# Cross attention and an expert feed-forward layer: the down projection with its split weight halves side by side, the folds split straight from PSUM

## The edit

In the down product of all but the last batch entry the weight operand now holds the upper half of the 64 columns beside their lower half, instead of one half written twice. Each of the two 128-row parts of the contraction is one matmul with the lower half of `z` and one with its upper half: four matmuls and not six, and the lower-times-lower product is now included. PSUM then holds, on partitions 0 to 63, the product with the upper weights, and on 64 to 127 that with the lower weights. ScalarE adds the bias to the second part (`h_low`), VectorE adds the two parts (`h_sum`), ScalarE makes the two upper copies from that sum (`relu`), and VectorE makes the lower one with the relu in the same instruction (`h_lo`).

The folds are split straight from PSUM, without the sum on VectorE. The biases of the eight experts are split into an upper and a lower row themselves, and go as rows R+2 and R+3 into `ub`; the rows of ones in `hb` grow from two to four, so the contraction of the expert's second operand grows from 66 to 68 rows.

The written order of the steps is changed on all four compute engines, mainly: the folds come earlier, `base(0)` and `base(1)` later, `scores(7)` and `project_v(7)` ahead of the first `expert`.

```diff
-        row_bias = sb("row_bias", [P, E, D])
+        bias_hl = [sb(f"bias{h}", [E, D], f32r) for h in (HI, LO)]
-        u_f = sb("u_f", [P, 2, 2, D])
-        dsel = sb("dsel", [P, 2, 2, KD, 2, R], f32r)
-        h_f = sb("h_f", [P, HD, S])
+        dsel = sb("dsel", [P, 2, KD, 2, R], f32r)
+        h_b = sb("h_b", [R, 2, S])
+        h_f = sb("h_f", [R, 2, S])
...
-            sp.wait_ge(q["bias8_ok"], 1)
-            sp.dma_start(row_bias[R:R + 1, :, :], bias8[:, :]).then_inc(q["bias_ok"], 16)
...
+            sp.wait_ge(q["bias_hi"], 1)
+            sp.wait_ge(q["bias_lo"], 1)
+            for h in (HI, LO):
+                sp.dma_start(raw(ub[R + 2 + h:R + 3 + h, :, :]), raw(bias_hl[h][:, :])).then_inc(q["bias_ok"], 16)
             sp.wait_ge(q["u_hi"], E // 2)
             sp.wait_ge(q["u_lo"], E // 2)
             sp.dma_start(raw(ub[R + 1:R + 2, :, :]), raw(ua[R:R + 1, :, :])).then_inc(q["u_row"], 16)
...
                 if b < B - 1:
-                    src = raw(dws[:, bass.ds(e, 1), :, :, :]).rearrange("p e h k (a r) -> p (e h k) a r", a=1)
-                    dst = dsel[:, b % 2, :, :, :, :].rearrange("p h k a r -> p (h k) a r")
-                    a.activation(dst, src.broadcast_to((P, 2 * KD, 2, R)), ACT.Copy).then_inc(q["dsel_ok"], 1)
+                    src = raw(dws[:, bass.ds(e, 1), :, :, :]).rearrange("p e h k r -> p (e h) k r")
+                    dst = dsel[:, b % 2, :, :, :].rearrange("p k h r -> p h k r")
+                    a.activation(dst, src, ACT.Copy).then_inc(q["dsel_ok"], 1)
...
-            def relu(b, e):
+            def h_low(b, e):
 
                 act.wait_ge(q["h_ready"], b + 1)
+                if b >= 2:
+                    act.wait_ge(q["h_sum"], b - 1)
+                a.activation(h_b[:, b % 2, :], h_ps[b][R:2 * R, :], ACT.Identity,
+                             bias=bd_sb[R:2 * R, bass.ds(e, 1)]).then_inc(q["h_bias"], 1)
+
+            def relu(b):
+
+                act.wait_ge(q["h_sum"], b + 1)
                 if b >= HD:
-                    act.wait_ge(q["h_lo"], b - HD + 1)
                     act.wait_ge(q["y_ready"], b - HD + 1)
-                bias = bd_sb[:, bass.ds(e, 1)]
-                a.activation(ha[:, b % HD, :], h_ps[b], ACT.Relu, bias=bias).then_inc(q["h_hi"], 1)
-                a.activation(h_f[R:2 * R, b % HD, :], h_ps[b][R:2 * R, :], ACT.Relu,
-                             bias=bd_sb[R:2 * R, bass.ds(e, 1)]).then_inc(q["relu_ok"], 1)
-                a.activation(hb[0:R, b % HD, :], h_ps[b][0:R, :], ACT.Relu,
-                             bias=bd_sb[0:R, bass.ds(e, 1)]).then_inc(q["hb_ok"], 1)
+                a.activation(ha[0:R, b % HD, :], h_f[:, b % 2, :], ACT.Relu).then_inc(q["h_hi"], 1)
+                a.activation(hb[0:R, b % HD, :], h_f[:, b % 2, :], ACT.Relu).then_inc(q["hb_ok"], 1)
...
             def u_hi(j):
-                act.wait_ge(q["u_sum"], j + 1)
-                copy_hi(ua[0:R + 1, 2 * j:2 * j + 2, :], u_f[0:R + 1, j % 2, :, :], q["u_hi"])
+                act.wait_ge(q["u_ready"], j + 1)
+                bank = fold_bank[j][0:R + 1, :].rearrange("p (e d) -> p e d", e=2)
+                copy_hi(ua[0:R + 1, 2 * j:2 * j + 2, :], bank, q["u_hi"])
...
+            def h_sum(b):
+
+                dve.wait_ge(q["h_bias"], b + 1)
...
+                v.tensor_tensor(h_f[:, b % 2, :], h_ps[b][0:R, :], h_b[:, b % 2, :], ALU.add).then_inc(q["h_sum"], 1)
+
             def h_lo(b):
 
-                dve.wait_ge(q["relu_ok"], b + 1)
                 dve.wait_ge(q["h_hi"], b + 1)
-                sub_lo(ha[R:2 * R, b % HD, :], h_f[R:2 * R, b % HD, :], ha[R:2 * R, b % HD, :], q["h_lo"])
...
+                v.scalar_tensor_tensor(out=ha[R:2 * R, b % HD, :], in0=h_f[:, b % 2, :], scalar=0.0,
+                                       in1=raw(ha[0:R, b % HD, :]), op0=ALU.max, op1=ALU.subtract).then_inc(q["h_lo"], 1)
...
-            def fold_sum(j):
...
-                v.tensor_tensor(u_f[0:R + 1, j % 2, :, :], bank, row_bias[0:R + 1, 2 * j:2 * j + 2, :], ALU.add).then_inc(q["u_sum"], 1)
-
             def fold_lo(j):
                 dve.wait_ge(q["u_hi"], j + 1)
-                sub_lo(ub[0:R + 1, 2 * j:2 * j + 2, :], u_f[0:R + 1, j % 2, :, :], ua[0:R + 1, 2 * j:2 * j + 2, :], q["u_lo"])
+                bank = fold_bank[j][0:R + 1, :].rearrange("p (e d) -> p e d", e=2)
+                sub_lo(ub[0:R + 1, 2 * j:2 * j + 2, :], bank, ua[0:R + 1, 2 * j:2 * j + 2, :], q["u_lo"])
...
                 elif b >= 1:
-                    pe.wait_ge(q["hb_ok"], b)
+                    pe.wait_ge(q["h_sum"], b)
                 for k in range(KD):
...
-                        last = mm_split(h_ps[b], [dsel[:, b % 2, h, k, :, :].rearrange("p a r -> p (a r)") for h in (HI, LO)],
-                                        [zs[:, b % DEEP, h, k, :] for h in (HI, LO)], k == 0, k == KD - 1)
+                        weights = dsel[:, b % 2, k, :, :].rearrange("p h r -> p (h r)")
+                        for h in (LO, HI):
+                            last = mm(h_ps[b], weights, zs[:, b % DEEP, h, k, :], k == 0 and h == LO, k == KD - 1 and h == HI)
```

More of the change, by code:

```diff
@@ L134, in xattn_ffn_program @@
         pick = sb("pick", [2, len(groups), 8], u32)
-        dsel = sb("dsel", [P, 2, 2, KD, 2, R], f32r)
-        h_f = sb("h_f", [P, HD, S])
+        dsel = sb("dsel", [P, 2, KD, 2, R], f32r)
+        h_b = sb("h_b", [R, 2, S])
+        h_f = sb("h_f", [R, 2, S])
+        h_last = sb("h_last", [P, S])
         ha = sb("ha", [P, HD, S], f32r)
@@ L166, in xattn_ffn_program @@
         stored = sem("stored")
-        names = ("warm_ok id0 id_ok mask0 mask_ok pow_ok ones_ok hone_ok bd_ok bias0 bias8_ok bias_ok "
+        names = ("warm_ok id0 id_ok mask0 mask_ok pow_ok ones_ok hone_ok bd_ok bias8_ok bias_hi bias_lo bias_ok "
                  "wq_summed wqc_ok mc_ready mc_f0 mc_f1 mc_hi mc_lo wv_hi wv_lo wb_hi wb_lo dw_hi dw_lo "
-                 "sg2_ok iv_ok muiv_ok tab_ok lossc_ready lossc_ok u_ready u_sum u_hi u_lo u_row u_twice "
+                 "sg2_ok iv_ok muiv_ok tab_ok lossc_ready lossc_ok u_ready u_hi u_lo u_row u_twice "
                  "x_hi x1_lo x_lo c_hi c1_lo c_lo t_ready t_f_ok t_hi t_lo v_ready v_hi v_lo st1_ok mom1_ok var1_ok rs1_ok "
@@ L174, in xattn_ffn_program @@
                  "var2_ok negm_ok rs2_ok z_ok z_ready z_hi z_sq z_lo l_ready nloss_ok best_ok pick_ok dsel_ok base_ok "
-                 "h_ready h_hi relu_ok hb_ok h_lo y_ready fin_ok").split()
+                 "h_ready h_bias h_sum h_hi relu_ok hb_ok h_lo y_ready fin_ok").split()
         q = {n: sem(n) for n in names}
@@ L290, in normalize, with bias_low @@
                                     ALU.add, ALU.mult).then_inc(q["z_ok"], 1)
+            def bias_low():
+                pool.wait_ge(q["bias_hi"], 1)
+                sub_lo(bias_hl[LO][:, :], bias8[:, :], bias_hl[HI][:, :], q["bias_lo"])
             def wb_lo():
@@ L306, in _ @@
                             pattern=[[-1, P]], channel_multiplier=1).then_inc(q["id_ok"], 1)
-            g.memset(row_bias[0:R, :, :], 0.0).then_inc(q["bias0"], 1)
-            for done in ("pow_ok", "mask_ok", "id_ok", "bias0"):
+            for done in ("pow_ok", "mask_ok", "id_ok"):
                 pool.wait_ge(q[done], 1)
@@ L320, in _ @@
             g.tensor_tensor(bias8[:, :], conv8[:, :], base8[:, :], ALU.add).then_inc(q["bias8_ok"], 1)
+            x_lo(2)
+            rstd1(1)
             c_lo(2)
-            rstd1(1)
-            x_lo(2)
             rstd1(2)
@@ L330, in _ @@
             x_lo(4)
-            x_lo(5)
[L332 to L337, removed]
+            rstd1(3)
+            c_lo(4)
+            rstd2(1)
+            normalize(1)
+            c_lo(5)
+            rstd1(4)
+            x_lo(5)
+            rstd1(5)
             rstd2(2)
-            c_lo(5)
             normalize(2)
-            rstd1(5)
             x_lo(6)
-            x_lo(7)
             rstd2(3)
@@ L346, in _ @@
             c_lo(6)
+            bias_low()
+            wb_lo()
+            x_lo(7)
+            rstd2(4)
             rstd1(6)
+            normalize(4)
             c_lo(7)
-            rstd2(4)
-            normalize(4)
             rstd2(5)
@@ L422, in select_down, with relu_last @@
                     a.activation(d_last[:, :, :, :], src.broadcast_to((P, KD, 2, R)), ACT.Copy).then_inc(q["dsel_ok"], 1)
-            def relu(b, e):
+            def h_low(b, e):
                 act.wait_ge(q["h_ready"], b + 1)
+                if b >= 2:
[4 more added lines that the diff above has]
+                act.wait_ge(q["h_sum"], b + 1)
                 if b >= HD:
-                    act.wait_ge(q["h_lo"], b - HD + 1)
                     act.wait_ge(q["y_ready"], b - HD + 1)
-                bias = bd_sb[:, bass.ds(e, 1)]
-                a.activation(ha[:, b % HD, :], h_ps[b], ACT.Relu, bias=bias).then_inc(q["h_hi"], 1)
-                a.activation(h_f[R:2 * R, b % HD, :], h_ps[b][R:2 * R, :], ACT.Relu,
```

(296 more changed lines are left out.)

## What the kernel has to compute

```python
def ffn(x, base_W, base_b, disc_mu, disc_sigma, down_W, down_b, up_W, up_b, conv_W, conv_b):
    base = einsum('btd,od->bto', x, base_W) + base_b
    ...                                    # losses of 8 experts from the mean of x and of x*x over a batch entry
    idx = argmin(losses, axis=0)           # one expert for each of the 8 batch entries
    h = relu(einsum('btd,bdr->btr', x, down_W[idx]) + down_b[idx][:, None, :])      # 256 -> 64
    a = einsum('btr,brd->btd', h, up_W[idx]) + up_b[idx][:, None, :]                # 64 -> 256
    y = einsum('btd,bod->bto', a, conv_W[idx]) + conv_b[idx][:, None, :]            # 256 -> 256
    return base + y
# x (8, 256, 256), ctx (8, 256, 256), float32
x = x + causal_attention(layernorm(x), ctx, ctx, w_q, w_k, w_v)
x = x + ffn(layernorm(x), ...)
```

## Where the time went without the edit

| | before |
|---|---|
| median of 3 runs | 92.33 us (92.15 to 93.7) |
| the profiled execution | 92.92 us |
| its span in the profile | 91.1 us |
| busy: TensorE matmul, VectorE, ScalarE, GpSimd | 85.8, 68.9, 63.2, 46.4 us |
| mean granted TensorE clock | 1.0 of full speed |

### Profiler output for the unedited kernel

One profiled execution on the slowest core, in us unless ns is written; L12 is line 12 of the kernel. 1 busy time (PEld: TensorE's weight loads), 2 busy tenths in 40 slices (PEclk: granted clock), 3 DMA queues, 4 the chain that ended last, 5 costly groups with the idle time before them and its releaser, 6 DMA issues.

```text
span 91.1 us, 2192 instructions
## 1 busy us (share of the span) xinstructions
PE 85.8 (94%) x648; PEld 76.5 (84%) x648; DVE 68.9 (76%) x221; ACT 63.2 (69%) x183; POOL 46.4 (51%) x79
## 2 busy tenths in 40 slices
PE   4999989999999999989999999999999999999960
PEld 1377867999798899789999999999999699979740
DVE  4415395989899996999898898999898798044480
ACT  2213917826795858699899978979999477954920
POOL 7503970394789489960999975818307240000000
PEclk9999999999999999999999999999999999999999
DMA  1999999999999920000000000820030303301236
GB/s 27 315 308 370 364 346 349 357 373 361 347 349 348 343 81 4 0 7 0 4 0 7 0 0 4 173 61 0 11 115 0 115 0 122 115 0 43 72 132 213
DMA packets 12858, 13.29 MB, mean 146 GB/s; under 512 B 1096, under 2 KB 12400, under 8 KB 12784
## 3 DMA queue, kind: packets, MB, share of 16 engines
q1 hardware_dynamic: 12560, 12.91, 44.7%
q10 hardware_dynamic: 288, 0.26, 0.8%
HBM read 10.53 MB, written 2.10 MB: 139 GB/s over the span
## 4 chain that ended last, share of the span: by engine, by line
PE 87%; DVE 5%; issue 2%; ACT 2%; DVEq 0%
PE ps_y L863 23%; PE ps_t L863 15%; PE ps_v L863 13%; PE ps_o L863 10%; PE ps_s L863 9%; PE ps_h L863 9%; PE ps_z L979 3%; PE ps_s L943 3%; DVE xs L582 2%; PE ps_z L863 1%; DVE vs L582 1%; ACT t_f L363 1%; ACT xs L363 1%; ACT wvs L363 1%; DVE x_sb L678 1%
## 5 line engine op out<-in xcount | busy, mean ns | idle before, releaser
L250 POOL TENSOR_TENSOR cs<-cT_sb,cs 128x512 fp32r<-128x512 f32 x6 | 7.7, 1291 | 8.5 <-ACT cs L363 8.5
L586 DVE BATCH_NORM_STATS2 stats<-x_sb 128x6 f32<-128x256 f32 x30 | 11.1, 412 | 0.9 <-DMA x_sb<-in_x 0.8
L863 PE MATMUL ps_t<-xs,mc 128*128 128x256 f32 x84 | 11.2, 282 | 0.3 <-DVE xs L582 0.3
L863 PEld LDWEIGHTS ps_t<-xs,mc 128*128 128x128 f32 x84 | 10.4, 188 | 0.7 <-DVE xs L582 0.7
L863 PE MATMUL ps_v<-wvs,cs 128*128 128x256 f32 x72 | 9.8, 285 | 0.2 <-DVE vs L582 0.2
L863 PE MATMUL ps_y<-wbs,zs 128*128 128x256 f32 x72 | 9.4, 280 | 0.0
L863 PEld LDWEIGHTS ps_v<-wvs,cs 128*128 128x128 f32 x72 | 9.0, 189 | 0.4 <-issue 0.4
L863 PE MATMUL ps_o<-vs,pts 128*128 128x256 f32 x63 | 9.0, 288 | 0.0
L863 PEld LDWEIGHTS ps_y<-wbs,zs 128*128 128x128 f32 x72 | 8.8, 189 | 0.0
L250 POOL TENSOR_TENSOR xs<-xT_sb,xs 128x512 fp32r<-128x512 f32 x6 | 7.7, 1290 | 1.6 <-ACT xs L363 1.6
L863 PEld LDWEIGHTS ps_o<-vs,pts 128*128 128x128 f32 x63 | 8.1, 190 | 0.2
(11 more groups left out here) (155 smaller groups left out, 226.8 us busy)
## 6 DMA issues: line engine op xcount, KB each, us to landing
xT_sb<-in_xT SPq DMA_DIRECT2D x8, 256.0 KB, 6.9
cT_sb<-in_ctxT SPq DMA_DIRECT2D x8, 256.0 KB, 7.0
x_sb<-in_x SPq DMA_DIRECT2D x8, 256.0 KB, 7.0
cw_sb<-in_conv_wT SPq DMA_DIRECT2D x4, 512.0 KB, 6.1
out<-x_sb SPq DMA_DIRECT2D x7, 256.0 KB, 2.2
up_sb<-in_up_aug SPq DMA_DIRECT2D x2, 260.0 KB, 4.6
dw_sb<-in_down_w SPq DMA_DIRECT2D x1, 512.0 KB, 6.8
ua<-ua SPq DMA_DIRECT2D x1, 512.0 KB, 4.5
```

The source lines that it names most:

```text
L250: g.tensor_tensor(lo, src, raw(hi), ALU.subtract).then_inc(done, 1)
L586: v.bn_stats(stats[:, b % 2, t, :], src[:, b, t, :]).then_inc(st_ok, 1)
L863: return t.matmul(dst, lhsT, rhs, start=start, stop=stop, skip_group_check=True)
```

## Timing with the edit

Faster: a run takes 1.2% less time than it did.

| | before | after |
|---|---|---|
| median | 92.86 us (15 runs, 92.15 to 93.7) | 91.91 us (15 runs, 90.7 to 92.47) |
| ratio after / before | | 0.988, 95% interval 0.9845 to 0.9916 |
| span of the profiled execution (its own time) | 91.1 us (92.92) | 90.3 us (92.13) |
| first fold product to last matmul (one profiled execution each) | 73.59 us | 72.62 us |
| TensorE busy and idle in this stretch | 73.05 and 0.54 us | 71.58 and 1.04 us |

The ratio compares the fast executions of both kernels alone (those at most 1.5% above the kernel's fastest), so it is not quite the quotient of the two medians of all runs, which are 0.95 us apart. By this ratio the change makes the kernel 1.2% faster, about 1.1 us.

A forecast was written before the change was run, and what follows sets the result against it. TensorE was taken to set the end (busy 85.8 of 91.1 us, 87% of the chain of waits). 92.33 us less 1.66 for 14 matmuls plus 0.1 for new waits gave 90.8 us, range 89.9 to 92.2 us.

The forecast's parts named there:

- the size of the saving itself: Seven down products on TensorE: two of six matmuls go from each, 14 x 0.119 = 1.66 us saved.
- the folds lie beside the path: Fold matmuls cost TensorE nothing new; VectorE loses four fold sums of 0.68 us, 2.7 us, off the path.
- charge 0.1 us for new waits: Down product to expert product: way grows from 1.45 to 1.85 us, mostly hidden behind other products; 0.1 us added.
- The prediction's sum of 1.5 us: Whole run: 1.66 us saved on matmuls, less 0.1 us for new waits.
- it hardly idles, so a matmul taken away there shortens the run: TensorE from the first down product on: removed matmuls count in full, 0.12 us each; moved ones do not.
- the prediction's strongest rival: Seven entries' `h` hand-overs come late: TensorE waits 0.5 us each, 3.5 us, about 94.2 us; slower by over 2%: 0.07.

## Review

### Why the prediction was right in direction and large by half

**Main cause.** The kernel is faster because TensorE has 14 matmuls less, two in each of seven down products. With two matmuls put back into each of them, and all else of the change kept, the kernel took 92.57 us, ratio 0.998 (0.9931 to 1.0032) to before; with the two taken out of the kernel before, and nothing else changed, it took 91.63 us, ratio 0.990 (0.9852 to 0.9948). The whole change stands at 0.988 (0.9845 to 0.9916). Its 91.91 us lie in the range of 89.9 to 92.2 us; the forecast of 90.8 us was worked out from the 92.33 us of three runs, where 15 runs gave 92.86 us, and about half of the 1.1 us between 90.8 and 91.91 us comes from that.

**Right: the size of the saving itself.** The prediction counted 0.71 us for a down product, 0.119 us for a matmul, 1.66 us in all. A down product that nothing held up went from 0.71 to 0.47 us in the chain of waits.

**Right: the folds lie beside the path.** With the folds of the change alone put into the kernel before, VectorE was busy for 66.4 us in place of 68.9, and the kernel took 93.15 us, ratio 1.0047 (1.0004 to 1.0091).

**Wrong in size: "charge 0.1 us for new waits".** From the first fold product to the last matmul, in one profiled execution each, the change won 73.59 - 72.62 = 0.97 us and not 1.66; the term measured 0.7 us. Some 0.5 us of it is idle time of TensorE, which rose from 0.54 to 1.04 us in this stretch; the other 0.2 us is matmul time, as TensorE's busy time fell by 1.47 us and not 1.66. The prediction's sum of 1.5 us therefore stands against a measured 1.1 us (1.2% of 92.86 us; 0.8 to 1.4 us by the interval). The step that was too strong is "it hardly idles, so a matmul taken away there shortens the run". That TensorE had hardly any idle time said that nobody was later than TensorE, not by how much the others were earlier. They were earlier by tenths of a microsecond only: in the kernel before with the 14 matmuls taken out, the first two down products passed on 0.48 us of 0.47, the next two nothing, all seven 0.92 us of 1.66. There two of the products that give the experts' losses began to wait for ScalarE (0.2 us each). Before them, one saving was lost at an expert product where the profile names no other engine (0.10 us idle, and 0.12 us more for its matmuls); what took that time is open.

**Not a fault of the longer way to `h` alone.** That way was the prediction's strongest rival: TensorE waiting some 0.5 us in each entry because ScalarE and VectorE pass `h` to and fro. The old order with the old way to `h` loses as much (0.92 us are left of 1.66) as the changed kernel (0.97 us are left). In the changed kernel TensorE's idle time lies between 70 and 79 us, where it is busy for 7.96 of 9 us (8.94 before). The longest piece, 0.67 us, stands before the expert product of entry 3: VectorE makes the lower half for it only behind the sum of entry 4 and the lower half of `z` of entry 6. Another 0.30 us before the expert product of entry 2 is put down to no engine. The Trainium skill, Perfetto Trace Analysis, "Optimizing Tensor Performance", says that independent groups of matmuls should rotate through PSUM banks, so that emptying one overlaps with the next. All split down products share one bank, but the trace shows no wait for it there: TensorE ran the base product of entry 4 until the down product of entry 5 began at 75.67 us, when the sum that reads the bank had ended (75.52 us). No run here gave the down products a second bank.

**Not one misplaced step.** With the step of VectorE that makes the lower half of `h` for entry 3 moved ahead, TensorE's wait of 0.67 us went, one of 0.52 us for ScalarE's squares came, and the stretch stayed at 72.61 us. With the loss products of entries 6 and 7 moved back on TensorE as well, the stretch grew to 73.06 us. Which change of order, or which further buffer, would win the missing 0.7 us is open: nothing tried here did. The new order of steps was not run by itself either; what is shown is that order, folds and new way to `h` together are worth nothing measurable without the smaller count, and a gain of one of them may hide a loss of another.

**What the profile before hinted at.** In the kernel before, between 60 and 70 us, TensorE was busy for 10.00 us, VectorE for 9.42 and ScalarE for 8.96 of 10 us. That was a warning that three engines run close together, and no measure of the loss: in the changed kernel the idle time lies between 70 and 79 us, where VectorE is busy for only 7.59 and ScalarE for 6.06 of 9 us. What held TensorE there, as far as the trace names it, is the order of the hand-overs, and a share of busy time does not show that.

### What to carry to other kernels

A matmul taken from an engine that never waits is worth its full time only as long as the operands of its next instructions are already there. Here, where two other engines hand it its operands in a written order, about 0.6 of it came through (0.97 and 0.92 us of 1.66); that share is of this kernel and no rule. A wait that the profile names is not yet the loss: take it away, and look whether the end moves. To find out what part of a bundle of changes pays, put the suspected part back alone and take it out alone; both here pointed at the count.

### What the runs showed that I had not expected

With the folds of the change alone in the kernel before, VectorE's busy time fell by 2.5 us and the run was no faster (ratio 1.0047), although VectorE is over 90% busy for long stretches: what counted here is when its hand-overs come, not how full it is.

The opening differs between executions by up to 1.0 us (first fold product at 13.80 to 14.79 us), which is about as much as the change wins. Between the first fold product and the first down product the kernel before and its version with four matmuls then agree within 0.01 us (34.29 and 34.30 us). A single time is a poor judge of a change of this size; the stretch behind the opening is a better one.
